# Gated cross-attention block: fewer weight splits, low parts moved between GpSimd and VectorE, new orders

## What was changed

Whole units are now kv0, q0, q1, q2, kv1, kv2 and o7; the values and the transposed probabilities aren't split either, so their product is one fp32 matmul. The rings become 11 slots of `raw` and 3 of `w_hi` and `w_lo`. A table says for each unit which engine makes which low part (v, g: 512 columns by VectorE, GpSimd; V, G: 1024). The sum of the two rope products goes from GpSimd to VectorE and the two products become one instruction; the scaling of the probabilities by the inverse sum goes from GpSimd to ScalarE, one instruction for each head. The written orders of all engines are new; the feed-forward splits `hid` now share memory with `ot` in place of `pt`.

```diff
-RAW = 6
+RAW = 11
 BY_BANK = 6
-UNSPLIT = 3
-SPLIT = 5
+SPLIT = 3
+NATIVE = [("kv", 0), ("q", 0), ("q", 1), ("q", 2), ("kv", 1), ("kv", 2), ("o", 7)]
...
-    LOW_BY = {"kv": "vvvg", "q": "vgvg", "o": "vgvg", "gu": "vgvg", "down": "vg"}
+    WIDE = {"v": 1, "V": 2, "g": 1, "G": 2}
+    LOW_BY = {(kind, n): by for kind, row in {
+        "kv": ("", "", "", "vggv"),
+        "q": ("", "", "", "ggvv", "vvvv", "Vvv", "gVv", "Vgv"),
+        "o": ("vvG", "gvgv", "ggvv", "VG", "VG", "VV", "VV", ""),
+        "gu": ("vvvg", "Vgv", "VG", "vvgv", "gvvg", "vv"),
+        "down": ("gv", "V", "V", "vv", "vv", "v"),
+    }.items() for n, by in enumerate(row)}
...
             def weigh_values(g):
...
-                product(ps_o[:, :], (v_hi[:, g, :], v_lo[:, g, :]), (pt_hi[:, g % 2, :], pt_lo[:, g % 2, :]),
-                        True, True).then_inc(o_done, 1)
+                pe.matmul(ps_o[:, :], values[:, g, :], probs_t[:, g % 2, :], start=True, stop=True).then_inc(o_done, 1)
...
             def project_out(g, some=range(HPG)):
...
+                    if g in WHOLE_OUT:
+                        b = slice(h * BANK, (h + 1) * BANK)
+                        pe.wait_ge(*arrived((("o", g), b.start, b.stop)))
+                        mm = pe.matmul(ps_acc[:, :], ot_whole[:, g % 2, c], raw[:, unit_no[("o", g)] % RAW, b],
+                                       start=False, stop=g == G - 1 and h == HPG - 1)
+                        continue
...
+            def normalise(g):
+                act.wait_ge(rinv_ok, g + 1)
+                for h in range(HPG):
+                    p = act.activation(prob[:, g % 2, h, :], prob[:, g % 2, h, :], ACT.Copy, scale=rinv[:, g % 2, h:h + 1])
+                p.then_inc(prob_ok, 1)
...
             def turn_pairs(unit):
...
-                dve.tensor_tensor(rope_c[:, n % 2, 0:h, :], ps, over_heads(cos, h), ALU.mult)
-                dve.tensor_tensor(rope_s[:, n % 2, 0:h, 0:half], ps[:, :, half:P], over_heads(sin[:, 0:half], h), ALU.mult)
-                dve.tensor_tensor(rope_s[:, n % 2, 0:h, half:P], ps[:, :, 0:half], over_heads(sin[:, half:P], h),
-                                  ALU.mult).then_inc(rope_ok, 1)
-
-            def split_v(p):
...
+                dve.tensor_tensor(roped[:, n % 2, :, 0:h, :], heads(ps).unsqueeze(1).broadcast_to([P, 2, h, P]),
+                                  tables[:, :, :].unsqueeze(2).broadcast_to([P, 2, h, P]), ALU.mult).then_inc(rope_ok, 1)
+
+            def rotate(unit):
...
+                by_cos, by_sin = (roped[:, n % 2, t, 0:h, :].rearrange("p h (a r) -> p h a r", a=2) for t in (0, 1))
+                dve.tensor_tensor(rotated[:, n % 2, 0:h, :].rearrange("p h (a r) -> p h a r", a=2), by_cos,
+                                  by_sin[:, :, ::-1, :], ALU.add).then_inc(rotated_ok, 1)
...
-            def split_probs(g):
...
         @block.gpsimd
...
-            def rotate(unit):
...
-            def normalise(g):
...
             low(("q", 3))
...
             low(("q", 6))
-            low(("o", 0), (0,))
-            rotate(("kv", 2))
-            low(("o", 0), (1,))
-
-            normalise(2)
-            low(("q", 7), (0,))
-            rotate(("q", 6))
-            low(("q", 7), (1,))
+            low(("o", 0))
+            low(("q", 7))
             low(("kv", 3))
```

More of the change, by code:

```diff
@@ L101, in gated_cross_attention_block @@
     BANKED = units[0:BY_BANK]
-    WHOLE = units[0:UNSPLIT]
+    WHOLE = [unit for unit in units if unit in NATIVE]
+    WHOLE_OUT = [g for g in range(G) if ("o", g) in WHOLE]
+    SPLIT_OUT = [g for g in range(G) if ("o", g) not in WHOLE]
     def cut(unit, step):
@@ L108, in highs_of @@
         return [(unit, a, b) for a, b in cut(unit, LOW if unit in BANKED else HIGH)]
-    LOW_BY = {"kv": "vvvg", "q": "vgvg", "o": "vgvg", "gu": "vgvg", "down": "vg"}
-    def lows_of(unit, by):
-        return [(unit, a, b) for (a, b), e in zip(cut(unit, LOW), LOW_BY[unit[0]]) if e in by]
-    split_order = units[len(WHOLE):]
+    WIDE = {"v": 1, "V": 2, "g": 1, "G": 2}
[6 more added lines that the diff above has]
+    }.items() for n, by in enumerate(row)}
+    def lows_of(unit, by):
+        out, at = [], 0
+        for e in LOW_BY[unit]:
+            to = min(at + WIDE[e] * LOW, unit_cols(unit))
+            if e.lower() in by:
+                out.append((unit, at, to))
+            at = to
+        return out
+    split_order = [unit for unit in units if unit not in WHOLE]
     split_no = {unit: n for n, unit in enumerate(split_order)}
@@ L152, in gated_cross_attention_block @@
         xn_lo = sb("xn_lo", [P, KC, S], F32R)
[L153 to L156, removed]
+        values = sb("values", [P, G, P])
+        probs_t = sb("probs_t", [P, 2, HPG * P])
         ot_hi = sb("ot_hi", [P, 2, HPG * P], F32R)
         ot_lo = sb("ot_lo", [P, 2, HPG * P], F32R)
-        hid_hi, hid_lo = pt_hi[:, :, 0:FW], pt_lo[:, :, 0:FW]
+        ot_whole = sb("ot_whole", [P, 2, HPG * P])
+        hid_hi, hid_lo = ot_hi[:, :, 0:FW], ot_lo[:, :, 0:FW]
         x_in = sb("x_in", [P, DM])
@@ L174, in gated_cross_attention_block @@
         prob = sb("prob", [P, 2, HPG, S])
-        silu, hid = (t[:, :, 0:2, :].rearrange("p n h r -> p n (h r)") for t in (rope_c, rope_s))
+        silu, hid = (roped[:, :, t, 0:2, :].rearrange("p n h r -> p n (h r)") for t in (0, 1))
         nmax = sb("nmax", [P, 2, HPG])
@@ L250, in high_done @@
             unit, a, b = piece
-            return w_hi_ok, [n for n, (u, c, d) in enumerate(highs) if u == unit and c <= a and b <= d][0] + 1
+            return w_hi_ok, [n for n, (u, c, d) in enumerate(highs) if u == unit and c < b <= d][0] + 1
         def low_done(piece):
@@ L388, in project @@
                         if before[0] == "kv":
-                            pe.wait_ge(v_lo_ok, before[1] + 1)
+                            pe.wait_ge(values_ok, before[1] + 1)
                     if unit in WHOLE:
@@ L516, in _ @@
+            weigh_values(0)
+            project(("kv", 1), (0, 1))
+            turn_rope(("q", 3))
             project(("kv", 1), (2, 3))
[L518 to L521, removed]
+            project(("q", 4), (0,))
+            turn_probs(1)
+            project(("q", 4), (1,))
             turn_rope(("kv", 1))
+            project(("q", 4), (2, 3))
+            weigh_values(1)
+            scores(2)
             project(("q", 5))
-            project(("kv", 2), (0,))
@@ L526, in _ @@
-            scores(2)
-            turn_probs(1)
             turn_rope(("q", 4))
-            project(("kv", 2), (1, 2, 3))
+            project(("kv", 2), (0, 1))
+            scores(3)
+            project(("kv", 2), (2,))
             turn_rope(("q", 5))
[L531 to L535, removed]
+            turn_probs(2)
+            project(("kv", 2), (3,))
+            project(("q", 6), (0,))
+            weigh_values(2)
@@ L548, in _ @@
+            weigh_values(3)
+            project(("q", 7), (2,))
             scores(5)
-            turn_probs(3)
-            weigh_values(2)
+            project(("q", 7), (3,))
+            project(("kv", 3), (0,))
+            turn_probs(4)
+            project(("kv", 3), (1, 2, 3))
+            project_out(1, (0, 1, 2))
             turn_rope(("q", 7))
-            project_out(1, (0,))
+            project_out(1, (3,))
+            project_out(2, (0,))
+            turn_probs(5)
             turn_rope(("kv", 3))
-            project_out(1, (1, 2, 3))
@@ L568, in _ @@
-            project_out(4)
+            project_out(4, (1, 2))
+            weigh_values(6)
+            project_out(4, (3,))
+            project_out(5, (0, 1, 2))
             turn_probs(7)
-            weigh_values(6)
-            project_out(5)
+            project_out(5, (3,))
+            project_out(6, (0,))
             weigh_values(7)
-            project_out(6)
+            project_out(6, (1, 2, 3))
             project_out(7)
@@ L662, in take_v @@
                 act.wait_ge(rope_ok, rope_no[("kv", p)] + 1)
[L663 to L664 removed]
+                act.activation(values[:, 2 * p:2 * p + 2, :], heads(ps_proj[proj_no[("kv", p)] % 2][:, 2 * P:4 * P]),
+                               ACT.Copy, scale=gate_tanh[:, 0:1]).then_inc(values_ok, 1)
             def take_rope(unit):
@@ L720, in _ @@
             bring_table(0, ACT.Exp)
+            seed_output()
+            take_context()
             take_rows_whole()
+            take_rows(0)
             take_gates()
             take_v(0)
[L724 to L727, removed]
             take_rope(("kv", 0))
-            high(("q", 2), (2, 3))
             take_rope(("q", 0))
-            high(("q", 3), (0,))
             bound_scores()
-            high(("q", 3), (1, 2, 3))
@@ L734, in _ @@
-            high(("kv", 1), (0,))
+            high(("q", 3), (0, 1, 2))
             exponentials(0)
-            high(("kv", 1), (1, 2, 3))
             take_rope(("q", 1))
-            high(("q", 4), (0,))
+            high(("q", 3), (3,))
+            normalise(0)
```

(226 more changed lines are left out.)

163 lines of the change are left out of this document (62 added, 101 removed), and 8 rows, old and new, of the table turns.

## What the kernel has to compute

```python
q = rope(heads(layernorm(x) @ wq)); k = rope(heads(context @ wk)); v = heads(context @ wv)
w = softmax(where(mask, q @ k.T / sqrt(128), -1e9))        # 8 groups of 4 query heads, one k and v each
x = x + tanh(g_xattn) * (join(w @ v) @ wo)
h = silu(layernorm(x) @ W_gate.T) * (layernorm(x) @ W_up.T)   # 1376 hidden columns
x = x + tanh(g_ffn) * (h @ W_down.T)
```

## Where the time went without the edit

| | before |
|---|---|
| median of 3 runs (lowest, highest) | 144.42 us (144.28, 145.0) |
| span of the profiled execution, slowest core | 142.2 us |
| spans of the 8 cores | 136.8 to 142.2 us |
| busy: PE, PE weight load | 120.3, 87.3 us |
| busy: DVE, ACT, POOL | 114.6, 87.6, 100.4 us |
| moved by DMA | 30.63 MB, mean 215 GB/s |
| chain that ended last | PE 26%, DVE 24%, issue 13%, SPq 13%, DMA 7%, ACT 7%, POOL 6% |

### One profiled run, no edit

One profiled execution on the slowest core, in us unless ns is written; L12 is line 12 of the kernel. 1 busy time (PEld: TensorE's weight loads), 2 busy tenths in 40 slices (PEclk: granted clock), 3 DMA queues, 4 the chain that ended last, 5 costly groups with the idle time before them and its releaser, 6 DMA issues.

```text
span 142.2 us, 2414 instructions; the slowest of 8 cores (136.8 to 142.2 us)
## 1 busy us (share of the span) xinstructions
PE 120.3 (85%) x544; PEld 87.3 (61%) x544; DVE 114.6 (81%) x165; ACT 87.6 (62%) x179; POOL 100.4 (71%) x74
## 2 busy tenths in 40 slices
PE   5359896599999996999779889999976997899790
PEld 5224342476576674868548678878765775687570
DVE  0021280799999999999999999999999899999942
ACT  4001141969488974979349879999770776867310
POOL 0000203659999999989949999869993999999500
PEclk9999999779999999999999999999999999999999
DMA  1999999999999996799294077684566625550002
GB/s 16 76 379 220 314 243 265 374 329 335 323 318 327 327 355 189 274 290 300 32 383 177 9 265 233 228 288 172 172 270 189 256 81 171 170 191 2 0 0 74
DMA packets 8477, 30.63 MB, mean 215 GB/s; under 512 B 1072, under 2 KB 1968, under 8 KB 6032
## 3 DMA queue, kind: packets, MB, share of 16 engines
q1 hardware_dynamic: 8464, 30.48, 66.4%
HBM read 30.21 MB, written 0.26 MB: 214 GB/s over the span
## 4 chain that ended last, share of the span: by engine, by line
PE 26%; DVE 24%; issue 13%; SPq 13%; DMA 7%; ACT 7%; POOL 6%; DVEq 1%; ACTq 0%; POOLq 0%
DVE w_lo L841 14%; SPq L321 10%; PE bank L351 8%; DMA raw<-in_w_kv 7%; PE bank L353 7%; PE bank L352 7%; ACT w_hi L614 4%; POOL w_lo L1096 2%; DVE rope_c L905 2%; POOL prob L1115 2%; ACT prob L686 2%; DVE bank L922 2%; POOL rotated L1109 1%; DVE rope_s L906 1%; DVE rope_s L907 1%
## 5 line engine op out<-in xcount | busy, mean ns | idle before, releaser
L1096 POOL TENSOR_TENSOR w_lo<-raw,w_hi 128x512 fp32r<-128x512 f32 (+1 forms) x47 | 73.0, 1577 | 3.2 <-ACT w_hi L614 3.2
L841 DVE TENSOR_TENSOR w_lo<-raw,w_hi 128x512 fp32r<-128x512 f32 (+1 forms) x54 | 69.2, 1303 | 4.6 <-ACT w_hi L614 4.5
L614 ACT ACTIVATE w_hi<-raw 128x1024 fp32r<-128x1024 f32 (+3 forms) x57 | 52.4, 958 | 7.4 <-DMA raw<-in_w_q 6.5
L1109 POOL TENSOR_TENSOR rotated<-rope_c,rope_s 128x512 f32<-128x512 f32 (+1 forms) x12 | 15.6, 1296 | 14.4 <-DVE rope_s L907 12.5
L351 PE MATMUL bank<-w_hi,xn_hi 128*128 128x512 f32 (+1 forms) x48 | 20.0, 417 | 4.9 <-DVE w_lo L841 3.2
L353 PE MATMUL bank<-w_hi,xn_lo 128*128 128x512 f32 (+1 forms) x48 | 18.7, 389 | 0.0
L352 PE MATMUL bank<-w_lo,xn_hi 128*128 128x512 f32 (+1 forms) x48 | 18.5, 386 | 0.0
L686 ACT ACTIVATE prob<-bank,nmax 128x128 f32<-128x128 f32 x32 | 11.3, 367 | 7.2 <-DVE nmax L925 7.1
L351 PEld LDWEIGHTS bank<-w_hi,xn_hi 128*128 128x128 f32 x48 | 9.1, 190 | 9.4 <-issue 8.3
L351 PE MATMUL bank<-w_hi,ot_hi 128*128 128x512 f32 x32 | 13.3, 416 | 1.4 <-DVE ot_lo L841 0.8
L1115 POOL TENSOR_TENSOR prob<-prob,rinv 128x512 f32<-128x512 f32 x8 | 11.4, 1429 | 2.6 <-DVE rinv L931 2.6
(11 more groups left out here) (76 smaller groups left out, 194.1 us busy)
## 6 DMA issues: line engine op xcount, KB each, us to landing
raw<-in_w_o SPq DMA_DIRECT2D x8, 1024.0 KB, 6.1
raw<-in_w_gu SPq DMA_DIRECT2D x5, 1024.0 KB, 5.0
raw<-in_w_q SPq DMA_DIRECT2D x16, 256.0 KB, 10.5
raw<-in_w_q SPq DMA_DIRECT2D x4, 1024.0 KB, 15.0
raw<-in_w_down SPq DMA_DIRECT2D x5, 512.0 KB, 4.5
raw<-in_w_kv SPq DMA_DIRECT2D x8, 256.0 KB, 9.0
raw<-in_w_kv SPq DMA_DIRECT2D x2, 1024.0 KB, 14.5
raw<-in_w_gu_last SPq DMA_DIRECT2D x1, 384.0 KB, 3.4
```

The costliest lines, as they stand in the source:

```text
L614: act.activation(piece_of(piece, "hi"), piece_of(piece, "raw"), ACT.Copy).then_inc(w_hi_ok, 1)
L841: return dve.tensor_tensor(out_lo, whole, f32(hi), ALU.subtract)
L1096: pool.tensor_tensor(piece_of(piece, "lo"), piece_of(piece, "raw"), f32(piece_of(piece, "hi")), ALU.subtract).then_inc(w_lo_pool_ok, 1)
L1109: pool.tensor_tensor(rotated[:, n % 2, 0:h, :], rope_c[:, n % 2, 0:h, :], rope_s[:, n % 2, 0:h, :], ALU.add).then_inc(rotated_ok, 1)
```

## Timing with the edit

The kernel now needs 4.2% less time.

The kernel after the change takes 138.57 us (137.75 to 139.01, 4 runs) against 144.58 us of the kernel before on the same chip: ratio 0.9575, 95% interval 0.9544 to 0.9605. That is 6.0 us faster, where 12 had been forecast.

What follows compares the result with a forecast made beforehand. The prediction took weight splitting, not TensorE, to pace the kernel from about 31 to 84 us, with VectorE busy 9.90 of 10. Sum: 144.4 - 8 - 4 - 2 + 2 = 132.4 us; predicted 132.5, range 126 to 140.

Steps and rivals of the forecast that it cites:

- GpSimd's relief speeds VectorE up: From about 31 to 84 us: GpSimd falls from 100 to about 38 us busy, VectorE needs 16 us less in all.
- that shortens the middle by 8 us: Middle stage, about 31 to 84 us: ScalarE caps it near 42 us of 50, so 8 us are taken there.
- The price on TensorE: Whole chunks cost 0.2 us more on 24 products: 4.8 us, of which 2 lie where TensorE paces.
- The norm: Ahead of the second layer norm: o7 without a split and fewer low parts queued give 4 us.
- The feed-forward term: Feed-forward stage: 2 us less.
- The way to a slower kernel: Split buffers cut to 3 make ScalarE wait for TensorE, holding up each softmax: about 147 us; chance of slower 0.09.

## Review

### Why the direction was right and the gain half of the forecast

**The main cause.** The gain comes from the four weight units (q2, kv1, kv2 and o7) that are multiplied whole instead of being split. With nothing else changed, the kernel before fell to 139.58 us beside 144.17 (ratio 0.969, 0.9664 to 0.9715); the full change gave 139.56 us on the same chip (0.9707, 0.9661 to 0.9753). Counting TensorE's work by the spacing of its matmuls and calling the rest idle, the four whole units alone took 1.6 us of idle time away before the first scores (the products of queries and keys), 4.4 from the first to the last and 2.1 from there to the norm, in the mean of the eight cores, for 2.9 us more work. Whole, a unit can be multiplied when it lands; split, TensorE waited for its parts as well (2.33 us ahead of the first chunk of q2, of which 1.6 us lie behind its landing). It also takes 16 low parts and 8 us of high parts off the other engines: VectorE fell from 114.6 to 99.2 us in a profile of the same kernel, with GpSimd still at 89.4. The three early units alone gave 0.9784 on another chip, o7 the rest. Which of the two, the wait that falls away or the work taken off the other engines, carries the stretch between the scores was not separated.

That the time came out inside the forecast's range of 126 to 140 us is in part luck: moving low parts off GpSimd, the scaling and the rotation, on which most of the forecast rested, netted to nothing beside the whole units.

**"GpSimd's relief speeds VectorE up" was right, "and that shortens the middle by 8 us" was wrong.** The engines came out nearly as forecast: GpSimd 37.2 us (38 forecast), VectorE 20 us less (16 forecast), ScalarE unchanged. But the attention up to the second norm shrank by only 2.9 us (109.8 to 106.9) where 10 had been forecast net (8 for the middle, 4 for the norm, less 2 for dearer products). With 18 units of 512 columns given back to GpSimd, VectorE's low part rose from 942 to 1128 ns, and the time was 139.0 us (ratio 0.9542), no worse than without (0.9575, on another chip). The step that failed is the reading of a busy row as the pace: VectorE at 9.90 of 10 looked like the limit. What can be won without taking work off TensorE is its own idle time. From the first to the last scores that was 11.9 us on the slowest core, only 3.4 us of it waits for low parts of weights; 8.9 us were left after the change (in the mean of the cores 6.8 of 11.8), 3.6 of them waits for the rotation, which the change had moved to VectorE. The Trainium skill states in SBUF — State Buffer, section "SBUF: two separate sides", that VectorE with two operands in SBUF and GpSimd lock each other out of a shared pair of ports; the traces agree in direction, 1315, 1128 and 942 ns a low part with GpSimd busy 100.4, 67.4 and 37.2 us.

**The price on TensorE, whole products that take longer than split ones, was sized right (4.8 us forecast, 4.2 measured), but it stands in the count in full, where the forecast took 2.** TensorE's work rose from 106.4 to 110.7 us while its idle time fell from 32.3 to 22.8. How much of the 4.2 lies where TensorE would have stood idle otherwise was not measured: no run takes away the dearer products alone. The Trainium skill says in FP8 and Floating Point Precision, section "TensorE Precision Notes", that true fp32 takes four passes through the array; the trace agrees roughly: 0.86 us for a whole 128x512 chunk (two records of 0.43) is 3.8 times the 0.228 of one fp32r matmul. The three of a split chunk take 0.69.

**The start was left out of the sum.** On the slowest cores idle time before the first scores fell by 3.8 us (14.4 to 10.6), more than in any other stage, and the forecast had no term for it. In the mean of the eight cores it fell by only 1.3 us, and by 5.0 between the first and the last scores. The difference is in part a stretch at a lower granted clock that the slowest core of the kernel before had there, behind its wait for q2 (the clock is the third number from the end):

```profile
20.00:30.00 10.00, 7.15 (x25) 4.19 (x23) 5.52 (x10) 4.66 (x10) 4.07 (x3) 0.83 0.98 304
```

Cores 0, 1 and 3 had 1.00 in that window. On the slowest core of the kernel after, such a stretch comes earlier, around the end of a wait of 4.2 us for the context:

```profile
0.00:10.00 10.00, 4.36 (x16) 3.56 (x16) 0.73 (x2) 2.01 (x3) 0.30 (x5) 0.93 0.64 133
10.00:20.00 10.00, 9.15 (x24) 3.92 (x23) 3.66 (x9) 2.78 (x7) 1.01 (x1) 0.90 1.03 263
```

**The norm, forecast at 4 us for o7 whole and fewer low parts ahead of it, gave less in the full change.** The time from the last scores to the norm fell by 2.6 us (22.0 to 19.4), nearly all of it work that the new order puts elsewhere. Idle time from the last scores to the norm went from 3.0 to 2.8 us; with only the four units whole it went to 0.9. In the full change TensorE waited there for the scaling on ScalarE (1.4 us at 96.85 us), a new wait.

**The feed-forward term (2 us) was right, its reason, the relief, probably not.** That stage lost 2.4 us of idle time: before, TensorE waited there 1.6 us for the products of gate and up and 0.6 us for a low part of them, after not at all. With eight of its low parts given back to GpSimd, or with the rings of before, these waits stayed away, so the new order is what is left to explain it; it was not tried alone. The same 2.4 us were given back in the attention against the kernel with only the four units whole (norm at 106.9 against 104.6 us on the slowest cores): 1.4 us are the values multiplied whole, about 1 us new waits. Which of the moved operations makes them was not settled; the scaling on ScalarE is unlikely to be the loss, since with it on GpSimd the kernel took 141.16 us beside 139.56 (ratios 0.978 and 0.9707).

**The way to a slower kernel, split rings of 3 that make ScalarE wait for TensorE, did not come.** ScalarE waited 0.3 us for slots. With the four units split again and the rings left at 3 it waited 7.4 us and the kernel took 154.9 us; a lower granted clock (0.82 to 0.84 in three stretches) came with it, so the two are not told apart.

### What to carry to other kernels

Before crediting a relief of helper engines, add up TensorE's own idle time by stage from the spacing of its matmuls, and see how much of it is waits for those helpers: that is all there is to win unless TensorE's work shrinks, and dearer products are set against it. A unit that arrives when TensorE has nothing else to do should be multiplied in the form in which it lands, even if that form costs TensorE a quarter more (0.86 against 0.69 us a chunk); a split saves TensorE the difference and may pay where the data wait for TensorE anyway, which was not tested here. Moving work between engines that are off the path can look large in the busy row (63 us off GpSimd here) and net to nothing in the time.

### What the runs showed of the hardware that was not expected

The gain differed between chips, and so did the granted clock. On the last chip TensorE was granted less than its full clock while it was busy without a break; a window of the kernel after there (PE busy, clock, DMA share, GB/s):

```profile
50.00:60.00 10.00, 10.00 (x39) 0.81 1.01 336
```

The same window has 1.00 on the first chip. The kernel after went from 138.57 to 139.56 us and its ratio from 0.9575 to 0.9707, while the kernel before hardly moved (144.58 and 144.17). The mean span of its cores over four executions fits that: 134.3 us at a mean granted clock of 0.99 on the first chip, 135.6 us at 0.94 on the last. The profile shows only a part of it. On the slowest core TensorE's matmuls were slower, but it waited 0.5 us for rotations instead of 3.6, and the span was 137.0 us against 136.9: there the lower clock filled time in which TensorE had waited. Since no kernel was run at both clocks on one chip, it is likely and not shown that the clock makes the difference.
